# Mixture-of-experts kernel: the tile beyond three found and fetched one expert ahead, its first layer with x held still, and unread products moved around the last counts

## The chip, the cores and the metric

The kernel runs on one core of one Trainium2 chip. The metric is the device time of one execution in microseconds (us). An execution agrees with another of the same kernel within some 0.3%.

## What is computed

N = 1354 tokens of D = 512 values pass a graph convolution and then two loops of a feed-forward layer with E = 8 experts of F = 1024.

```python
x = x + adj @ (layernorm(x) @ gnn_weight) + bias
z0 = z = layernorm(x)
for _ in range(2):
    xn = rmsnorm(z) * norm_w
    combine = two best of 4 groups by softmax(xn @ w_macro.T),
              in each the better of its 2 experts by softmax(xn . w_micro)   # [T, 8], 2 entries per row
    h = silu(einsum('td,efd->tef', xn, w1))
    y = einsum('tef,edf->ted', h, w2)
    z = z + einsum('ted,te->td', y, combine)
x = x + z
```

## The kernel before

Tokens are padded to 11 tiles of 128. Each float32 product is made of three float32r products: every operand is split into a high part (a copy that rounds, by ScalarE, `split_hi`, line 499) and a low part (a subtraction, by VectorE, `lo`, line 879), and high*high, high*low and low*high are added up in PSUM.

After the convolution, which is not changed, each loop L has two parts.

**Routing.** Tiles are taken in NQ = 4 groups of three (the last has two). PE makes the logits of a tile (`logits`, line 700), VectorE ranks them (`route_a`) and leaves a mask. From the mask PE makes running counts with a triangle of ones: those of the first expert alone, spread over all partitions (`running`, line 711), and those of all 8 experts on 8 partitions (line 719). VectorE takes the first (`take_e0`, line 945, three instructions, one for each tile of 128 slots), and the second (`take_counts`, line 959), which is stored to DRAM. `found` turns counts into the row indices of the tokens of an expert. `idle(n)` issues n products that nobody reads, on W1, so that PE is busy while it waits.

**Experts.** Each of 8 experts has M = 3 tiles of 128 slots for its tokens. For expert k, POOL gathers the rows of z by index (`xin`) and their combine weights (`wsel`, line 424). VectorE scales them (line 1092), PE turns them (`turn_x`, line 663), ScalarE and VectorE split them into xT. PE makes the first layer in 8 blocks of 128 hidden rows by 384 slots (lines 814 to 816), ScalarE applies SiLU twice (lines 563, 564), VectorE subtracts (`h_lo`). Then come three output tiles of the second layer (lines 857 to 859). After output tile 0, PE turns tile 0 of the next expert's x; after output tile 1, tiles 1 and 2. VectorE takes each output tile times its weight (`take_y`, line 1127), and POOL adds it to DRAM by index (line 428). Between the layers, VectorE splits the next W1, four chunks, and scales the next x, one tile behind every chunk from the second on. Beside the first layer it splits W2 (`w2_lo`) and finds the next expert's rows by comparing its counts with slot numbers (`find`, line 1113, 1408 columns each).

An expert with over 384 tokens needs further tiles: each engine reads the number of such tiles so far from a small table in SBUF (`value_load`) and loops over `over(g)` between the two layers. With these inputs there is one such tile in all, in the fourth expert of the second loop. In `over`, VectorE counts and finds the rows (line 1182), POOL gathers them (`xin_ov`, `wsel_ov`), VectorE scales (line 1193), PE turns, and both layers follow: the first holds a 128x128 block of W1 still and moves 128 slots past it (lines 830 to 832), the second holds the hidden values still and moves 512 columns of W2 (lines 839 to 841).

The combine weights themselves are computed late: `combine` (lines 976 to 987) by VectorE beside the first expert's first layer, behind h_lo 2. SP then stores them (`wts` to DRAM), and only then can POOL gather any `wsel`.

Engines run their own instruction streams in order; waits are on semaphores. The order on VectorE around an expert is the order of the lines in the code below.

## Time and profile before

| | |
|---|---|
| time, median of 3 runs | 838.88 us (838.62 to 841.38) |
| profiled execution, its own time | 840.04 us |
| span of its trace | 838.2 us |
| PE busy | 782.9 us, 93% |
| VectorE busy | 527.0 us, 63% |
| ScalarE busy | 342.2 us, 41% |
| POOL busy | 245.5 us, 29% |
| mean granted clock of PE | 0.967 |

Busy time of an engine is what its instructions took. PE is TensorE's products, PEld its weight loads, DVE is VectorE, ACT ScalarE, POOL GpSimd, SP SyncE. The span goes from the first to the last instruction. The clock is given as a share of full speed: 1.00 is 2.4 GHz, 0.50 is 1.2 GHz. A number in brackets behind an instruction, with an arrow, is how long its engine was idle before it and what ended that.

### The profile page before, as it was taken

The numbers are of one execution on the slowest core, as the hardware profiler recorded it, in microseconds if no ns is written. First come the engines' busy times: TensorE is split into PE (matmuls) and PEld (weight loads), VectorE is DVE, ScalarE is ACT, GpSimd is POOL, SyncE is SP. The second block draws the span as 40 slices with busy tenths as digits, with TensorE's granted clock in tenths as the row PEclk, the third lists the DMA queues.
The fourth block names the chain that finished last, engine by engine and source line by source line (L and its number), as shares of the span: only waits on it lengthen the run. The fifth ranks groups of instructions, "written<-read, shape, count | busy, mean of one in ns | idle before, by whom it ended". The sixth has DMA issues, their size and how long they took to land.

```text
span 838.2 us, 11088 instructions
## 1 busy us (share of the span) xinstructions
PE 782.9 (93%) x4002; PEld 688.9 (82%) x4002; DVE 527.0 (63%) x956; ACT 342.2 (41%) x602; POOL 245.5 (29%) x177
## 2 busy tenths in 40 slices
PE   5999999889999999999999988999993999999995
PEld 4778788678989989899897868898893989889894
DVE  6837765658768686586845266686862058686641
ACT  4424433424446444454454433363451316344340
POOL 0000000105374553645534010534413022431502
PEclk9999999999999999999999979999995599999998
DMA  7655554727877978879777522757661046765313
GB/s 245 146 202 182 191 193 167 253 77 245 192 182 213 195 227 183 182 217 194 208 164 155 160 69 72 211 167 190 218 156 51 2 126 171 178 224 144 57 22 38
DMA packets 56671, 135.54 MB, mean 162 GB/s; under 512 B 13888, under 2 KB 13888, under 8 KB 56592
## 3 DMA queue, kind: packets, MB, share of 16 engines
q1 hardware_dynamic: 40592, 102.27, 36.0%
q0 software_dynamic: 16000, 32.23, 22.9%
q8 instruction: 48, 0.79, 0.4%
q14 instruction: 31, 0.25, 0.1%
HBM read 104.13 MB, written 30.35 MB: 160 GB/s over the span
## 4 chain that ended last, share of the span: by engine, by line
PE 73%; DVE 13%; DMA 5%; issue 3%; ACT 2%; POOL 1%; DVEq 1%; POOLq 0%; ACTq 0%; SPq 0%
PE h_ps L816 10%; PE h_ps L814 10%; PE h_ps L815 10%; PE y_ps L859 7%; PE y_ps L857 7%; PE y_ps L858 7%; DVE W L879 5%; PE y_ps L668 4%; PE xt_ps L663 4%; PE y_ps L670 4%; PE y_ps L669 4%; DMA xin<-z_rows,idx 2%; PE h_ps L700 2%; DVE hT L879 2%; DMA out<-y_out,idx_out 1%
## 5 line engine op out<-in xcount | busy, mean ns | idle before, releaser
L814 PE MATMUL h_ps<-area,W 128*128 128x384 f32 x512 | 171.4, 335 | 0.3 <-issue 0.3
L815 PE MATMUL h_ps<-area,W 128*128 128x384 f32 x512 | 171.3, 335 | 0.0
L816 PE MATMUL h_ps<-area,W 128*128 128x384 f32 x512 | 171.3, 335 | 0.0
L879 DVE TENSOR_TENSOR W<-raw,W 128x1024 fp32r<-128x1024 f32 (+1 forms) x132 | 157.1, 1204 | 19.3 <-ACT W L499 19.2
L499 ACT CAST W<-raw 128x1024 fp32r<-128x1024 f32 (+1 forms) x132 | 130.4, 1034 | 81.2 <-PE y_ps L859 78.8
L424 POOL DMA_INDIRECT xin<-z_rows,idx x48 | 61.1, 1273 | 328.1 <-DVE idx L934 318.0
L857 PE MATMUL y_ps<-W,hT 128*128 128x512 f32 x384 | 152.0, 396 | 0.0
L859 PE MATMUL y_ps<-W,hT 128*128 128x512 f32 x384 | 150.1, 391 | 0.0
L858 PE MATMUL y_ps<-W,hT 128*128 128x512 f32 x384 | 149.8, 390 | 0.0
L428 POOL DMA_INDIRECT out<-y_out,idx_out x48 | 79.1, 1648 | 129.4 <-DMA out<-y_out,idx_out 80.1
L563 ACT ACTIVATE tmp<-h_ps 128x384 f32<-128x384 f32 x128 | 63.0, 492 | 116.7 <-PE h_ps L816 116.1
L879 DVE TENSOR_TENSOR hT<-tmp,hT 128x384 fp32r<-128x384 f32 x128 | 71.2, 557 | 56.2 <-ACT hT L564 56.2
L814 PEld LDWEIGHTS h_ps<-area,W 128*128 128x128 f32 x512 | 96.4, 188 | 1.3 <-issue 0.7
L1127 DVE TENSOR_SCALAR y_out<-y_ps,wsel 128x512 f32<-128x512 f32 x48 | 35.9, 748 | 97.3 <-PE y_ps L859 97.3
L815 PEld LDWEIGHTS h_ps<-area,W 128*128 128x128 f32 x512 | 96.3, 188 | 0.6
L816 PEld LDWEIGHTS h_ps<-area,W 128*128 128x128 f32 x512 | 96.2, 188 | 0.0
L859 PEld LDWEIGHTS y_ps<-W,hT 128*128 128x128 f32 x384 | 72.1, 188 | 15.4
L858 PEld LDWEIGHTS y_ps<-W,hT 128*128 128x128 f32 x384 | 72.2, 188 | 14.0
L857 PEld LDWEIGHTS y_ps<-W,hT 128*128 128x128 f32 x384 | 72.2, 188 | 13.8
L499 ACT CAST area<-xt_ps 128x512 fp32r<-128x512 f32 x49 | 27.4, 589 | 131.3 <-PE xt_ps L663 131.3
L424 POOL DMA_INDIRECT wsel<-combine,idx x48 | 57.5, 1199 | 61.2 <-DMA combine<-wts 47.1
L1113 DVE TENSOR_SCALAR_CACHE_REDUCE junk<-cb,slot_f 128x1408 f16<-128x1408 f16 x42 | 70.2, 1672 | 0.0
(165 smaller groups left out, 1022.7 us busy)
## 6 DMA issues: line engine op xcount, KB each, us to landing
raw<-w SPq DMA_DIRECT2D x128, 512.0 KB, 5.2
raw<-adj_t SPq DMA_DIRECT2D x11, 704.0 KB, 4.4
z_rows<-zbuf SPq DMA_DIRECT2D x22, 256.5 KB, 3.2
cb<-counts SPq DMA_DIRECT2D x16, 352.0 KB, 5.7
raw<-x SPq DMA_DIRECT2D x11, 256.0 KB, 3.5
half<-x SPq DMA_DIRECT2D x11, 256.0 KB, 2.6
out<-half SPq DMA_DIRECT2D x11, 256.0 KB, 3.4
hT<-z_rows SPq DMA_DIRECT2D x11, 256.0 KB, 5.4
```

The source lines that it names most:

```text
L424: pool.indirect_dma_start(dst, None, rows, bass.IndirectOffsetOnAxis(ap=index, axis=0)).then_inc(ready, 16)
L428: pool.indirect_dma_start(rows, bass.IndirectOffsetOnAxis(ap=index, axis=0), src, None, compute_op=ALU.add).then_inc(ready, 16)
L499: act.copy(dst, src).then_inc(ready, 1)
L563: act.activation(tmp[:, fb % 2, :], h_ps[:, fb % 3, 0:MT], ACT.Silu)
L814: pe.matmul(dst, w1_part(0, kd, fb), xT[0][:, kd, :], start=(kd == 0), stop=False)
L815: pe.matmul(dst, w1_part(0, kd, fb), xT[1][:, kd, :], start=False, stop=False)
L816: mm = pe.matmul(dst, w1_part(1, kd, fb), xT[0][:, kd, :], start=False, stop=(kd == KD - 1))
L857: pe.matmul(dst, ah, w2_part(0, kf), start=(kf == 0), stop=False)
L858: pe.matmul(dst, ah, w2_part(1, kf), start=False, stop=False)
L859: mm = pe.matmul(dst, al, w2_part(0, kf), start=False, stop=(kf == KF - 1))
L879: dve.tensor_tensor(dst, src, hi.bitcast(F32), ALU.subtract).then_inc(ready, 1)
L1113: ins = dve.tensor_scalar(junk[:, t, :], cb[:, k % E % 3, :], slot_f[:, t:t + 1], 0.0, ALU.is_le, ALU.add, accum_out=cnt[:, 0, t:t + 1])
```

## The change

- **The tile beyond three, ahead.** `find_over` (VectorE) and `gather_over` (POOL) find and fetch the first 128 slots beyond three for the next expert, whether it has such a tile or not; `scale_over` scales them. For an expert after the first, `find_over` stands between `x_lo(k+1, 0)` and `take_y(k, 1)`, `gather_over` behind POOL's adds of output tile 0, and `scale_over` in front of the first layer. For the first expert of a loop they stand behind h_lo 3, behind the three wsel gathers, and behind h_lo 7. Inside `over`, the next tile is found, fetched and scaled at the end instead of the beginning.
- **Its first layer** holds the tile's x still (128 slots) and moves 512 columns of W1, in two halves; the SiLU'd halves are turned by PE, then split. Unread products stand between (5, 4 and 4).
- **Finding.** `find` for tile t leaves out the first t*128 counts. The first expert's index is made and fetched tile by tile (`found_e0`, semaphore s_idx0).
- **Counts.** `running_all` is a function of its own and can be issued apart from `running`; the order of takes on VectorE in the second loop changes. SP loads the count rows (`cb`) only after the first expert's x has landed.
- **combine** moves from behind h_lo 2 to behind h_lo 5 (of the loop's first expert). The first W2 split of the first loop moves in front of the scaling.
- **Unread products:** first loop 5, 10 and 7 where 4 and 24 stood; second loop 42 ahead (38) and 5, 8, 3 and 4 behind (20); between the first turns 3, 3, 5 (5, 5, 5).

```diff
@@ sync
+                for t in range(M):
+                    sp.wait_ge(s_xin[t], 16 * (E * L + 1))
                 for e in (1, 0, 2):
                     load_counts(e)
...
@@ gpsimd
+            def gather_over(L, k, start):
+                pool.wait_ge(s_oi, start + k)
+                pool.sem_inc(s_begun)
+                gather(xin_ov[:], zg[L], idx_ov[:, 0:1], s_ox)
+                gather(wsel_ov[:], wt[L], idx_ov[:, 0:1], s_ox)
...
-                pool.wait_ge(s_idx, first + 1)
                 for t in range(M):
+                    pool.wait_ge(s_idx0, M * L + t + 1)
                     gather(xin[:, t, :], zg[L], token(first, t), s_xin[t])
                 pool.wait_ge(s_wst, 16 * (L + 1))
...
                     k = first + e
+                    if e == 0:
+                        gather_over(L, k, start)
...
                     def over(g):
-                        pool.wait_ge(s_oi, g)
-                        pool.sem_inc(s_begun)
-                        gather(xin_ov[:], zg[L], idx_ov[:, 0:1], s_ox)
-                        gather(wsel_ov[:], wt[L], idx_ov[:, 0:1], s_ox)
                         pool.wait_ge(s_oyt, g)
...
                         pool.nop().then_inc(s_oend, 1)
+                        gather_over(L, k + 1, g)
...
                         add(out, idx_out[:, k % 3, t:t + 1], y_out[:, t, 0:D], s_oadd)
+                        if t == 0 and e + 1 < E:
+                            gather_over(L, k + 1, start)
...
@@ scalar, over
+                        for h in range(HALVES):
+                            act.wait_ge(s_oh, g * HALVES + (h + 1))
+                            act.activation(hid_ov[:, h * 512:(h + 1) * 512], h_ps[:, h, :], ACT.Silu
                                            ).then_inc(s_osilu, 1)
+                        for h in range(HALVES):
+                            act.wait_ge(s_oht, g * HALVES + (h + 1))
+                            split_hi(hT_ov[0][:, h * 512:(h + 1) * 512], over_bank(h), s_ohh)
...
@@ tensor
+            def running_all(L, q):
+                tiles = groups[q]
+                nt = len(tiles)
                 if NQ * L + q > 0:
                     pe.wait_ge(s_ct, NQ * L + q)
...
                         for q, tiles in enumerate(groups):
-                            if i == min(tiles[-1] + 4, n_tiles) and q < NQ - 1:
+                            if i == tiles[-1] + (2 if q == NQ - 2 else 3):
                                 running(L, q)
+                                if q < NQ - 2:
+                                    running_all(L, q)
+                    idle(5)
                     running(L, NQ - 1)
-                    idle(20)
+                    idle(8)
+                    running_all(L, NQ - 2)
+                    idle(3)
+                    running_all(L, NQ - 1)
+                    idle(4)
...
                     def over(g):
-                        pe.wait_ge(s_os, g)
+                        pe.wait_ge(s_os, g + k)
                         turn(xt_ps[:, 0, :], xin_ov[:, 0:D], s_ot)
+                        idle(5)
                         pe.wait_ge(s_oxl, g)
                         pe.wait_ge(s_hh, KF * (k + 1))
+                        for h in range(HALVES):
+                            product(h_ps[:, h, :], [([xT_ov[i][:, kd * P:(kd + 1) * P] for i in range(2)],
+                                                     [w1_half(i, kd, h) for i in range(2)]) for kd in range(KD)], s_oh)
                         pe.wait_ge(s_w2l, CH * (k + 1))
+                        for h in range(HALVES):
+                            pe.wait_ge(s_osilu, g * HALVES + (h + 1))
+                            turn(over_bank(h), hid_ov[:, h * 512:(h + 1) * 512], s_oht)
+                            idle(4, W2)
...
@@ vector
+            def found_e0(k, t):
+                step(dve.scalar_tensor_tensor(out=spill[:, t:t + 1], in0=cnt[:, NQ - 1, t:t + 1], scalar=float(TOK),
+                                              in1=slot_f[:, t:t + 1], op0=ALU.is_ge, op1=ALU.mult))
+                dve.tensor_tensor(idx[:, k % 3, t:t + 1], cnt[:, NQ - 1, t:t + 1], spill[:, t:t + 1], ALU.add
+                                  ).then_inc(s_idx0, 1)
...
-                ins = dve.tensor_scalar(junk[:, t, :], cb[:, k % E % 3, :], slot_f[:, t:t + 1], 0.0, ALU.is_le, ALU.add,
-                                        accum_out=cnt[:, 0, t:t + 1])
+                ins = dve.tensor_scalar(junk[:, t, t * P:], cb[:, k % E % 3, t * P:], slot_f[:, t:t + 1], float(t * P),
+                                        ALU.is_le, ALU.add, accum_out=cnt[:, 0, t:t + 1])
...
+            def find_over(k, start):
+                dve.wait_ge(s_oend, start)
+                step(dve.tensor_scalar(junk[:, 0, MT:], cb[:, k % E % 3, MT:], slot_f[:, M:M + 1], float(MT), ALU.is_le,
+                                       ALU.add, accum_out=cnt_ov[:]))
...
+                dve.tensor_scalar(idx_out_ov[:], idx_ov[:], pad_row[:, 0:1], None, ALU.min).then_inc(s_oi, 1)
+
+            def scale_over(k, start):
+                dve.wait_ge(s_ox, start * 32 + k * 32)
+                dve.scalar_tensor_tensor(out=xin_ov[:, 0:D], in0=xin_ov[:, 0:D], scalar=xin_ov[:, D:D + 1],
+                                         in1=w_norm[:], op0=ALU.mult, op1=ALU.mult).then_inc(s_os, 1)
...
                     for q in range(NQ):
                         tiles = groups[q]
+                        if q >= 1:
+                            take_e0(L, q - 1)
                         if q >= 2:
-                            take_e0(L, q - 2)
                             take_counts(L, q - 2)
                         route_a(L, q)
...
                         h_lo(k, fb)
                         if e == 0 and fb == 0:
                             tables(L)
-                        if e == 0 and fb == 2:
+                        if e == 0 and fb == 3:
+                            wait_counts(k)
+                            find_over(k, start)
+                        if e == 0 and fb == 5:
                             combine(L)
                     if e == 0:
-                        wait_counts(k)
-                        start = first_overflow(dve, L)
-                    step(dve.tensor_copy(slot_ov[:], slot_f[:, M:M + 1]))
+                        scale_over(k, start)
...
                     def over(g):
-                        dve.wait_ge(s_oend, g)
+                        dve.wait_ge(s_oxh, g)
+                        lo(xT_ov[1], xt_ps[:, 0, :], xT_ov[0], s_oxl)
+                        for h in range(HALVES):
+                            c = slice(h * 512, (h + 1) * 512)
+                            dve.wait_ge(s_ohh, g * HALVES + (h + 1))
+                            lo(hT_ov[1][:, c], over_bank(h), hT_ov[0][:, c], s_ohl)
+                        dve.wait_ge(s_oy, g)
+                        dve.tensor_scalar(y_ov[:, 0:D], xt_ps[:, 1, :], wsel_ov[:, e:e + 1], None, ALU.mult
+                                          ).then_inc(s_oyt, 1)
+
+                        dve.wait_ge(s_oend, g + 1)
                         dve.tensor_scalar(junk[:, 0, :], cb[:, e % 3, :], slot_ov[:, 0:1], 0.0, ALU.is_le, ALU.add,
                                           accum_out=cnt_ov[:]).then_inc(s_ostep, 1)
...
+                        scale_over(k + 1, g)
```

## Rows read from the trace of the kernel before

**Rows 1.** Busy time of each engine by stretch of the span, with clock and DMA share.

```profile
508.70:630.30 121.60, 120.77 (x636) 110.53 (x636) 87.00 (x141) 55.17 (x95) 42.13 (x31) 1.00 0.61 171
...
630.30:673.10 42.80, 29.20 (x125) 27.28 (x125) 6.77 (x19) 8.79 (x23) 7.74 (x8) 0.56 0.10 26
```

**Rows 2.** Timeline around the one tile beyond three: start us, us, engine, line.

```profile
629.99 0.34 PE L816 MATMUL h_ps<-area,W 128*128 128x384 f32 x1
...
632.81 1.68 DVE L1182 TENSOR_SCALAR_CACHE_REDUCE junk<-cb,slot_ov 128x1408 f16<-128x1408 f16 x1 [0.92 <-DVE slot_ov L1178]
...
639.23 0.94 POOL L424 DMA_INDIRECT wsel_ov<-combine,idx_ov  x1 [0.30 <-issue]
...
641.73 0.75 DVE L1193 SCALAR_TENSOR_TENSOR xin_ov<-xin_ov,w_norm 128x512 f32<-128x512 f32 x1 [6.53 <-DMA wsel_ov<-combine,idx_ov]
...
645.05 0.47 PE L830 MATMUL h_ps<-area,W 128*128 128x128 f32 x1 [1.40 <-DVE area L879]
...
673.11 0.39 PE L857 MATMUL y_ps<-W,hT 128*128 128x512 f32 x1
...
673.31 0.75 DVE L1202 TENSOR_SCALAR y_ov<-xt_ps,wsel_ov 128x512 f32<-128x512 f32 x1 [6.72 <-PE xt_ps L841]
...
674.90 1.79 POOL L428 DMA_INDIRECT out<-y_ov,idx_out_ov  x1 [34.73 <-DVE y_ov L1202]
```

**Rows 3.** Timeline of an ordinary expert, between its two layers.

```profile
595.42 0.39 PE L857 MATMUL y_ps<-W,hT 128*128 128x512 f32 x1
...
597.00 0.15 DVE L1178 COPY slot_ov<-slot_f 128x1 f32<-128x1 f32 x1
...
598.04 2.36 DVE L879 TENSOR_TENSOR W<-raw,W 128x1024 fp32r<-128x1024 f32 x2 [0.89 <-ACT W L499]
...
600.68 0.39 PE L859 MATMUL y_ps<-W,hT 128*128 128x512 f32 x1
...
601.16 0.66 PE L663 MATMUL xt_ps<-ident,xin 128*128 128x128 f32 x4
```

**Rows 4.** The chain that ended last, in order of time: start us, us, what.

```profile
824.34 4.90 DMA out<-y_out,idx_out
```

**Rows 5.** Timeline of the first expert of the first loop, engines DVE, POOL, PE.

```profile
186.44 0.18 DVE L976 TENSOR_REDUCE esum<-ex 128x11 f32<-128x44 f32 x1
...
188.26 0.25 DVE L987 TENSOR_TENSOR wts<-num,pick 128x88 f32<-128x88 f32 x1
...
191.66 0.95 POOL L424 DMA_INDIRECT wsel<-combine,idx  x1 [24.84 <-DMA combine<-wts]
...
199.73 0.39 PE L859 MATMUL y_ps<-W,hT 128*128 128x512 f32 x1
...
201.54 0.66 PE L663 MATMUL xt_ps<-ident,xin 128*128 128x128 f32 x4 [1.42 <-DVE xin L1092]
```

**Rows 6.** Stretches during and after a gap of PE: us, busy, clock, DMA share, GB/s.

```profile
172.00:174.50 2.50, 0.00 (x0) 1.00 0.34 131
...
176.00:177.40 1.40, 1.40 (x4) 0.50 0.00 0
...
178.20:180.00 1.80, 1.80 (x12) 0.98 0.00 0
```

**Rows 7.** Timeline of the first expert's last gather, first loop, POOL and DVE.

```profile
165.87 0.95 POOL L424 DMA_INDIRECT xin<-z_rows,idx  x1 [0.30 <-issue]
...
173.14 0.75 DVE L1092 SCALAR_TENSOR_TENSOR xin<-xin,w_norm 128x512 f32<-128x512 f32 x1 [3.11 <-DMA xin<-z_rows,idx]
```

**Rows 8.** Timeline of the counts in the second loop, engine DVE.

```profile
484.65 0.20 DVE L912 COPY lg<-h_ps 128x36 f32<-128x36 f32 x1 [2.19 <-PE h_ps L700]
...
486.12 0.65 DVE L945 TENSOR_SCALAR_CACHE_REDUCE junk<-h_ps,left,cnt 128x384 f16<-128x384 f32 x1
...
488.08 0.60 DVE L959 TENSOR_SCALAR CT<-xt_ps,carry 8x384 f16<-8x384 f32 x1
...
494.76 0.17 DVE L934 TENSOR_TENSOR idx<-cnt,spill 128x3 uint32<-128x3 f32 x1
```

More of the change, by code:

```diff
@@ L601, in _ @@
             root(n_tiles - 1, 1)
+            start = 1
             for L in range(LOOPS):
@@ L778, in turn_x @@
                 turn(xt_ps[:, t % 2, :], xin[:, t, 0:D], s_xt)
+            start = 1
             for L in range(LOOPS):
@@ L1143, in _ @@
                         dve.reciprocal(rrms[:, n:n + len(tiles)], rms[:, n:n + len(tiles)]).then_inc(s_rr, 1)
-                    take_e0(L, NQ - 2)
-                    take_counts(L, NQ - 2)
                 else:
@@ L1148, in _ @@
                 take_e0(L, NQ - 1)
-                found(first, cnt[:, NQ - 1, :])
+                if L > 0:
+                    take_counts(L, NQ - 2)
                 take_counts(L, NQ - 1)
@@ L1155, in _ @@
                                       ).then_inc(s_sum, 1)
+                    w2_lo(first, 0)
                 for t in range(M):
@@ L1214, in _ @@
                         x_lo(k + 1, 0)
+                        find_over(k + 1, start)
                     take_y(k, 1)
```

95 lines of the change are left out of this document (43 added, 52 removed).

## The prediction

> **What bounds the kernel now.** I read the page first, then the stretches, then the timeline of four places. In the stretches TensorE is busy in 120.8 of 121.6 us over four experts [rows 1]: expert work is bound by products, and nothing that other engines do there counts unless it makes PE wait. The exception is the one tile beyond three that these inputs need, in the fourth expert of the second loop: 42.8 us with the mean clock at 0.56 [rows 1]. PE issues the last first-layer product at 629.99 and the ordinary second layer starts at 673.11; between ordinary experts' layers there is no gap [rows 2, 3]. The tile costs 673.1 - 630.2 = 42.9 us: 12 us of finding and fetching, then 96 products of 128 columns at the lower clock, then 24 of 512.
>
> **The tile itself.** Found and fetched ahead, its rows are there when PE arrives. New chain, from 630.2: transposes and one eviction and one subtraction, first product at about 632.8 (before, the same hop took from 641.73 to 645.05, less the 0.75 us scaling, so 2.6) [rows 2]. 24 products of 512 columns: PE's pace on those is (600.68 - 595.42) / 23 = 0.229 us [rows 3], so 5.5 us, to 638.3. Then SiLU of the second half, its transposes and four unread products, 2.6 us, to 640.9; evictions and subtractions run beside these. 24 products of the second layer, 5.5 us, to 646.4. That is 26.7 us earlier than 673.1. Bounds: entering the loop may cost 1 us more; at half clock 11 us more.
>
> **But the tile's tail gets a new wait.** The vector code inside the tile now goes on: it waits until y was added, finds the next tile (there is none, it does so all the same), and waits for that gather before it scales. Behind it on VectorE stand the splits of the next W1, the scaling of the next x, and so PE's `turn_x` after one output tile. From the start T of the ordinary second layer: y_ov is taken at T + 0.2, POOL's add starts at T + 1.8 [rows 2]. A quiet add takes 4.9 us [rows 4]: T + 6.7. Finding takes 2.4 (632.81 with its four small followers), POOL starts 1.0 later, the second gather 1.25 behind the first, and its landing 2.5 (639.23 to 641.73) [rows 2]: T + 13.9. Scaling 0.75, two splits 2.4 and the scaling of x 0.75 [rows 2, 3], with some loop exit: T + 18.2. One output tile is T + 5.5, where PE turned x without a wait before. PE stands 12.8 us, and then runs some 4 us at the lower clock, 2.0 us lost (next part). Net for the tile: -26.7 + 14.8 = -11.9 us; bounds -13.5 (no clock loss) and -7 (an add under load, 3.7 more).
>
> **The same wait at each loop's first expert.** There `find_over` is put behind h_lo 3, `combine` moves from behind h_lo 2 to behind h_lo 5, and `scale_over` stands, unconditionally, behind h_lo 7. It waits for a gather that POOL issues only after `combine`, its store, and the three wsel gathers. In the first loop `combine` ran from 186.44 to 188.43 [rows 5]. Added ahead of it are one h_lo (0.5) and W2 split (1.2), find_over (1024 of 1408 columns of a 1.68 us count [rows 2], and four small ones: 2.0), two finds (1.6, 1.5) and two more h_lo (1.0): it ends 7.8 us later, at 196.2. The store's way to POOL took 191.66 - 188.43 = 3.2 us [rows 5]: 199.4. Five gathers at 1.25 each [rows 2]: the fifth starts at 204.4, lands 2.5 later at 206.9. Then scaling 0.75 with the table's load behind it, two splits, x's scaling: PE turns x at 211.0. It is through with its output tile at 199.96 and turned x at 201.54 before [rows 5]. So +9.5 us. The second loop has the same five rows and gives +9.7. All else on the page that PE could do meanwhile is behind `turn_x`.
>
> A PE left idle pays twice. Idle through 172.0 to 174.5, it was at 0.50 until 177.4 and at 0.98 from 178.2 [rows 6]: about 4 us at 1.2 GHz, 2.0 us of 2.4 GHz work lost. So each first expert costs +11.6; bounds 9.3 (the clock holds) and 16.4 (a landing as slow as the 7.3 us of [rows 7]). Both: +23.2. A quiet landing is what I take: the next experts' W2 is in by then and W1's loads wait behind the held VectorE.
> The Trainium skill (TensorE: Matmul & The Clock Gate, Part 1) says the same against this change: "the default state is throttled, and activity releases the throttle". By it all three new waits pay; without it the sum would be 6 us lower.
>
> **Ordinary experts.** The step behind the slot copy goes. VectorE started its W1 split 0.89 us after that copy ended (597.15 to 598.04) [rows 3]. The row names ScalarE's split as releaser; but in the tile the same 0.92 us follows the same copy, with the copy as releaser [rows 2]. So I read it as the table's value load standing behind a wait. Now it can run while h_lo 7 does, as it does on ScalarE. PE stood 601.16 - 600.91 = 0.25 us on that chain [rows 3]; 11 experts have it: -2.7 at best, 0 at worst; I take -2.0. Against it stand find_over (2.0) and scale_over (0.75) in each. find_over lies beside PE's second output tile, where take_y comes 0.8 later and nothing needs it. scale_over lies in the first layer, in which VectorE idled 2.7 us before h_lo 7 and now has 0.4 less to find. In the first loop its gather queues behind an add and may be up to 2 us late; the same slack covers it. Two POOL gathers, 2.5 us, lie in POOL's idle time. Without that cover each would cost up to 1 us, 11 in all.
>
> **Counts, first loop.** Each third of the first expert's rows is fetched as soon as found. The last gather starts 0.9 earlier than 165.87, and the count rows (1.1 MB) no longer share its way: it took 7.3 us to 173.14 [rows 7]. Quiet it took 3.75 at most (xin_ov's, issued 1.25 before wsel_ov's, was there at 641.73 [rows 2]): landed at 168.7, 4.4 us sooner. But fewer unread products leave PE idle from 164.7 to 167.5, as long as the gap in [rows 6], so the turns run slowly: I take -3.5 of up to -6, and at least -1.5.
> By the Trainium skill (DMA: Bandwidth & Descriptors, the SWDGE path) such a transfer is 2.0 us plus bytes over 436 GB/s, 2.6 us for these 256 KB, estimated; by that this term would be nearer -6 and the sum 2.5 us lower. The 7.3 us of the row shows that load counts.
>
> **Counts, second loop.** The running count of all experts for the second group now waits (s_ct) for take_counts of the first, which stands behind take_e0 of the second: one take 1.96, one take_counts 0.75 (488.08 to the next group's 488.9), 0.7 of latency: PE waits 3.1 us with the last tiles' logits behind it. The third group's logits reach VectorE at 484.65 [rows 8] + 3.1 + 0.9 of moved products = 488.6. From there: routing 1.4, count product 0.9, take 1.96, take_counts 0.75, routing 1.4, product 0.4, first third 0.95: 496.4, where the index was ready at 494.93 [rows 8]. The last gather starts 1.4 us later and lands about 1 us quicker. With a chance of the lower clock in the gap (+1.8): +1.0, bounds -1 and +5. The 4 more unread products ahead of loop two end at 466.2, before z arrives at 466.9: 0.
>
> **Sum.** -11.9 + 23.2 - 2.0 - 3.5 + 1.0 = +6.8 us. The profiled execution took 840.04 us (span 838.2), so 846.8; the median of three is 838.88, so 845.7 is what I predict: slower by 0.8%.
>
> **Rivals.**
> - Not held at the first expert: the fetch has landed when VectorE comes to it. Then both 11.6 fall away: 822.5 us. It decides in favour of faster once the two waits cost less than 16.4 together, 8.2 each. For it: VectorE is late itself there. Against: even with `combine` 7.8 us earlier POOL got its wsel only at 191.66 [rows 5], and five gathers and a landing are 7.5 us. 12%.
> - No tail wait behind the tile (only its gain counts): 845.7 - 14.8 = 831. Against it stands the order in the code. 12%.
> - Same steps, cheaper: the clock holds (-6), or gathers land faster: 836.4 to 841.4. 10%.
> - Dearer: the tile's products at the lower clock (+9 to +11), gathers under load (+3.3 each), routing at half clock: 851 to 866. The products do not do what the change says if the clock stays down. 16%.
> - The forecast, 841.5 to 851: 50%.
>
> Within 0.3% of 838.88 (836.4 to 841.4) is what a measurement cannot tell from no change. Slower 66%, same 10%, faster 24%. Range 830 to 858: outside lie the first rival and the far end of the dear one.
>
> **What would show it.** VectorE idle before xin_ov's scaling at each loop's first expert, released by wsel_ov's DMA, ending near S + 26.5 after that expert's first SiLU S; PE idle 10 to 12 us before the next `turn_x`; clock 0.5 for about 4 us thereafter. The tile: 512-column products at 0.229, second layer about 16 us after the first; then a PE gap of about 13 us. The first loop's first layer starting near 174. PE waiting on the counts step near 483. I am wrong if those gaps are under 8 us, or the tile keeps the lower clock.

## The result, and the profile after

The changed kernel takes 845.39 us (median of 15 runs, 843.38 to 846.78). The kernel before, timed beside it, takes 841.76 us (median of 15). One of those fifteen executions, 859.5 us, fell in a slower state and is left out of the ratio. The ratio is 1.0047, 95% interval 1.0035 to 1.0059: **slower by 0.47%, some 4.0 us** (the two medians differ by 3.6), more than the 0.3% that tells a change from none. I had said 845.7 us. Half of that closeness is luck: the difference I worked out was +6.8 us, on a median of 838.88 from three runs, and fifteen runs put the kernel before at 841.8.

The profiled execution took 845.16 us with a span of 843.3 us. PE was busy for 773.9 us (782.9 before), VectorE for 558.8 (527.0), POOL for 279.2 (245.5). So PE does 9 us less and the kernel is 5.1 us longer: new waits have taken more than the saved work.

Where the 5.1 us lie is read best from one mark that both kernels have: the first SiLU of an expert's first layer on ScalarE. S is that of a loop's first expert. Columns are us between marks, in the two profiled executions.

| stretch | before | after | difference | my term |
|---|---|---|---|---|
| start to S of loop one | 180.12 | 176.88 | -3.24 | -3.5 |
| first expert, loop one | 36.06 | 46.72 | +10.66 | +11.6 |
| six ordinary experts | 208.65 | 206.55 | -2.10 | (below) |
| last expert, loop two's start and counts | 86.23 | 87.90 | +1.67 | +1.0 |
| first expert, loop two | 35.34 | 46.65 | +11.31 | +11.6 |
| two ordinary experts | 69.40 | 68.82 | -0.58 | (below) |
| expert with the tile | 77.30 | 64.69 | -12.61 | -11.9 |
| three ordinary experts | 104.54 | 103.30 | -1.24 | all eleven: -2.0 |
| last expert to the end | 40.56 | 41.79 | +1.23 | 0 |
| sum | 838.20 | 843.30 | +5.10 | +6.8 |

**The tile.** Stretches of the changed kernel from the loop's first layer to the tile, over the tile, and behind it (us; busy time of PE, PEld, DVE, ACT, POOL; granted clock; DMA share; GB/s), which answer to [rows 1]:

```profile
515.60:647.30 131.70, 121.43 (x633) 111.69 (x634) 94.49 (x166) 55.03 (x95) 49.44 (x38) 0.96 0.59 169
647.30:664.40 17.10, 16.12 (x78) 13.15 (x77) 3.17 (x6) 7.40 (x11) 6.49 (x6) 1.00 0.18 48
664.40:683.00 18.60, 6.50 (x30) 5.21 (x28) 7.67 (x12) 0.00 (x0) 3.55 (x3) 0.79 0.24 57
```

The tile's 42.8 us at a clock of 0.56 have become 17.1 at 1.00. But in the four experts ahead PE now stands for 10 of 131.7 us (0.8 of 121.6 before), and behind the tile for 12 of 18.6. PE's timeline in the tile (start us, us):

```profile
647.88 0.60 PE L680 MATMUL xt_ps<-ident,xin_ov 128*128 128x128 f32 x4
...
650.61 0.50 PE L685 MATMUL h_ps<-W,area 128*128 128x512 f32 x1 [0.98 <-DVE area L908]
...
658.94 0.39 PE L870 MATMUL xt_ps<-W,area 128*128 128x512 f32 x1
...
664.40 0.39 PE L886 MATMUL y_ps<-W,hT 128*128 128x512 f32 x1
```

It has no wait for rows any more (before 12.2 us [rows 2]) and is through in 664.40 - 647.88 = 16.5 us; I had said 16.2.

**The tail.** VectorE, POOL and PE behind it:

```profile
664.60 0.75 DVE L1251 TENSOR_SCALAR y_ov<-xt_ps,wsel_ov 128x512 f32<-128x512 f32 x1 [5.09 <-PE xt_ps L872]
671.31 1.68 DVE L1255 TENSOR_SCALAR_CACHE_REDUCE junk<-cb,slot_ov 128x1408 f16<-128x1408 f16 x1 [5.95 <-POOLq L501]
...
678.37 0.75 DVE L1187 SCALAR_TENSOR_TENSOR xin_ov<-xin_ov,w_norm 128x512 f32<-128x512 f32 x1 [4.67 <-DMA wsel_ov<-combine,idx_ov]
679.03 2.35 DVE L908 TENSOR_TENSOR W<-raw,W 128x1024 fp32r<-128x1024 f32 x2
```

```profile
682.11 1.11 PE L680 MATMUL xt_ps<-ident,xin 128*128 128x128 f32 x4 [12.10 <-DVE xin L1135]
```

VectorE stands twice, 5.95 us for the add to land and 4.67 us for the fetch of a tile that doesn't exist, and the W1 splits stand behind it. With T = 664.40, PE turns x at T + 17.7 (said: T + 18.2) after 12.1 us idle (said: 12.8).

**The first expert of loop one**, POOL, VectorE and PE, which answer to [rows 5]:

```profile
195.67 0.95 POOL L435 DMA_INDIRECT wsel<-combine,idx  x1 [27.51 <-DMA combine<-wts]
...
200.69 0.95 POOL L435 DMA_INDIRECT wsel_ov<-combine,idx_ov  x1 [0.31 <-issue]
201.95 0.95 POOL L435 DMA_INDIRECT xin<-z_rows,idx  x1 [0.30 <-issue]
```

```profile
192.53 0.25 DVE L1030 TENSOR_TENSOR wts<-num,pick 128x88 f32<-128x88 f32 x1
...
203.17 0.76 DVE L1187 SCALAR_TENSOR_TENSOR xin_ov<-xin_ov,w_norm 128x512 f32<-128x512 f32 x1 [7.47 <-DMA wsel_ov<-combine,idx_ov]
...
206.57 0.75 DVE L1135 SCALAR_TENSOR_TENSOR xin<-xin,w_norm 128x512 f32<-128x512 f32 x1
```

```profile
207.37 1.11 PE L680 MATMUL xt_ps<-ident,xin 128*128 128x128 f32 x4 [10.43 <-DVE xin L1135]
```

The rows that I had named come as forecast: scaling at S + 26.3 (said: 26.5), PE's turn at S + 30.5 (said: 30.9), and as wide a gap in loop two (10.21 us). One more row counts, POOL's 201.95: x's own rows are fetched only behind the tile's. It comes back in the second experiment. The clock in and behind this gap, to be set beside [rows 6]:

```profile
203.00:207.00 4.00, 0.00 (x0) 0.00 (x0) 3.46 (x4) 0.00 (x0) 3.19 (x3) 0.50 0.61 150
207.00:211.00 4.00, 3.63 (x11) 3.06 (x12) 4.00 (x6) 0.59 (x1) 3.39 (x3) 0.52 0.98 325
211.00:215.00 4.00, 4.00 (x19) 3.23 (x19) 2.96 (x8) 0.00 (x0) 3.39 (x3) 1.00 0.91 271
```

**The counts.** In loop one the gathers are issued no earlier than before (166.76 against 165.87, and 0.85 us of that lie ahead of the first logits), but the last one lands 3.7 us behind its issue, where it took 7.3 [rows 7]. POOL's first gather of the kernel before, then POOL of the changed kernel:

```profile
163.05 1.24 POOL L424 DMA_INDIRECT xin<-z_rows,idx  x1 [161.67 <-DVE idx L934]
```

```profile
164.03 1.14 POOL L435 DMA_INDIRECT xin<-z_rows,idx  x1 [162.66 <-DMA z_rows<-zbuf]
...
166.76 1.40 POOL L435 DMA_INDIRECT xin<-z_rows,idx  x1 [0.30 <-issue]
```

```profile
170.48 0.75 DVE L1135 SCALAR_TENSOR_TENSOR xin<-xin,w_norm 128x512 f32<-128x512 f32 x1 [0.79 <-DMA xin<-z_rows,idx]
```

In loop two PE waits for `take_counts`, as said, and then runs 12 us at the lower clock, which I had not said. PE, VectorE, then stretches. The second loop's logits start 4.5 us later than before, so 494.68 answers to 484.65 of [rows 8] plus 5.5, where I had said 4.0 (3.1 of wait and 0.9 of moved products):

```profile
490.55 0.69 PE L740 MATMUL xt_ps<-upto,mask 128*8 128x384 bf16 x3 [2.81 <-DVEq L1004]
```

```profile
494.68 0.20 DVE L941 COPY lg<-h_ps 128x36 f32<-128x36 f32 x1 [4.25 <-PE h_ps L717]
```

```profile
487.00:491.00 4.00, 1.19 (x10) 0.66 (x9) 2.62 (x9) 0.67 (x3) 0.00 (x0) 0.96 0.02 0
491.00:495.00 4.00, 4.00 (x19) 3.65 (x18) 0.28 (x2) 1.21 (x3) 0.00 (x0) 0.50 0.01 2
495.00:499.00 4.00, 4.00 (x20) 3.58 (x18) 1.50 (x9) 2.99 (x6) 0.00 (x0) 0.50 0.06 0
499.00:503.00 4.00, 3.69 (x12) 2.67 (x13) 3.55 (x18) 0.00 (x0) 0.00 (x0) 0.50 0.00 0
```

### The profile page after: what moved, and what is told of

It is laid out like the page before. It is cut to its first block, busy times and chain, and to the rows that moved or that the text cites. A ratio compares the mean times of both kernels' runs of the same rounds, so it can differ in the third digit from the quotient of the medians.

```text
span 843.3 us, 11085 instructions
## 1 busy us (share of the span) xinstructions
PE 773.9 (92%) x3941; PEld 679.9 (81%) x3941; DVE 558.8 (66%) x1054; ACT 340.5 (40%) x590; POOL 279.2 (33%) x209
## 4 chain that ended last, share of the span: by engine, by line
PE 78%; issue 9%; DVE 6%; DMA 3%; POOL 2%; ACT 1%; POOLq 0%; DVEq 0%; SPq 0%; ACTq 0%
PE y_ps L887 10%; PE y_ps L886 10%; PE y_ps L888 10%; PE h_ps L849 9%; PE h_ps L847 9%; PE h_ps L848 9%; PE y_ps L685 4%; PE y_ps L687 4%; PE y_ps L686 4%; PE xt_ps L680 4%; PE y_ps L698 2%; PE h_ps L717 2%; DVE W L908 2%; DMA wsel_ov<-combine,idx_ov 1%; POOL xin L435 1%
## 5 line engine op out<-in xcount | busy, mean ns | idle before, releaser
L435 POOL DMA_INDIRECT xin<-z_rows,idx x48 | 62.9, 1311 | 324.4 <-DMA z_rows<-zbuf 162.7
L886 PE MATMUL y_ps<-W,hT 128*128 128x512 f32 x384 | 153.9, 401 | 0.0
L888 PE MATMUL y_ps<-W,hT 128*128 128x512 f32 x384 | 151.4, 394 | 0.0
L887 PE MATMUL y_ps<-W,hT 128*128 128x512 f32 x384 | 151.4, 394 | 0.0
L439 POOL DMA_INDIRECT out<-y_out,idx_out x48 | 81.5, 1698 | 99.1 <-DMA out<-y_out,idx_out 50.8
L888 PEld LDWEIGHTS y_ps<-W,hT 128*128 128x128 f32 x384 | 72.9, 190 | 15.7
L886 PEld LDWEIGHTS y_ps<-W,hT 128*128 128x128 f32 x384 | 73.4, 191 | 14.3 <-DVE hT L908 0.2
L887 PEld LDWEIGHTS y_ps<-W,hT 128*128 128x128 f32 x384 | 73.2, 191 | 14.2
L435 POOL DMA_INDIRECT wsel<-combine,idx x48 | 59.5, 1239 | 68.4 <-DMA combine<-wts 54.4
L1157 DVE TENSOR_SCALAR_CACHE_REDUCE junk<-cb,slot_f 128x1408 f16<-128x1408 f16 (+2 forms) x42 | 64.7, 1540 | 0.0
```

Source lines behind the costliest of these rows:

```text
L435: pool.indirect_dma_start(dst, None, rows, bass.IndirectOffsetOnAxis(ap=index, axis=0)).then_inc(ready, 16)
L439: pool.indirect_dma_start(rows, bass.IndirectOffsetOnAxis(ap=index, axis=0), src, None, compute_op=ALU.add).then_inc(ready, 16)
L886: pe.matmul(dst, ah, w2_part(0, kf), start=(kf == 0), stop=False)
L887: pe.matmul(dst, ah, w2_part(1, kf), start=False, stop=False)
L888: mm = pe.matmul(dst, al, w2_part(0, kf), start=False, stop=(kf == KF - 1))
L1157: ins = dve.tensor_scalar(junk[:, t, t * P:], cb[:, k % E % 3, t * P:], slot_f[:, t:t + 1], float(t * P), ALU.is_le, ALU.add, accum_out=cn ...
```

## Experiments

Times are medians; the kernel before stood at 841.7 to 842.3 us in these runs. Ratios are to it, with 95% intervals; where a run is set against the changed kernel, it is against 845.39 us. The mark table above was made for each; start to S alone varies from 175.8 to 179.9 us between kernels that do the same up to there, so single terms are read from the marks behind it. These scatter too, between kernels that do the same in a stretch: the first expert takes 46.5 to 48.0 us in loop one and 46.2 to 47.5 in loop two, the expert with the tile 64.6 to 66.3, the way into loop two 87.4 to 89.0 (once 92.2). A difference of a microsecond in one of these four shows nothing by itself.

**`combine` back.**

```diff
+                        if e == 0 and fb == 2:
+                            combine(L)
                         if e == 0 and fb == 3:
                             wait_counts(k)
                             find_over(k, start)
-                        if e == 0 and fb == 5:
-                            combine(L)
```

> One part undone in the changed kernel: `combine` back behind h_lo 2, everything else as changed. Theory A (the wait of each loop's first expert comes from `combine` being later, which shifts the store, POOL's wsel, xin_ov, wsel_ov and x gathers): `combine` ends near S + 8.3, wsel starts 3.2 later, wsel_ov lands near S + 19.4, about where h_lo 7 is done (S + 18.8); x for the next expert is gathered 7.3 us earlier, and PE turns x near S + 23.2 in place of S + 30.5. That is 7.3 us per loop, and up to 1.8 more each if the clock holds: 827 to 831 us against 845.4. Rival B (the unconditional `scale_over` and find_over themselves hold VectorE, wherever `combine` stands): the turn stays near S + 30 and the time at 845.

830.36 us (829.69 to 830.58), ratio 0.9866 (0.9826 to 0.9906): 15.0 us less than the changed kernel. POOL's gather of x and PE's turn, loop one (S = 175.82):

```profile
194.68 0.95 POOL L435 DMA_INDIRECT xin<-z_rows,idx  x1 [0.30 <-issue]
```

```profile
200.31 1.11 PE L680 MATMUL xt_ps<-ident,xin 128*128 128x128 f32 x4 [4.43 <-DVE xin L1135]
```

The turn comes at S + 24.5, in loop two at S + 22.3. The first experts take 41.5 and 37.0 us in place of 46.7, so 5.2 of loop one's 10.7 us come back and 9.7 of loop two's 11.3. Theory A holds for some two thirds of the loss in all and for half of it in loop one, from one line moved by three blocks. I had expected the turn at S + 23.2.

**`scale_over` out of the way.**

```diff
-                    if e == 0:
-                        scale_over(k, start)
...
+                    if e == 0:
+                        scale_over(k, start)
                     take_y(k, 0)
```

> One statement moved in the changed kernel: the first expert's `scale_over` goes behind the four W1 splits and the scalings of x (these inputs have no tile in a first expert). Theory A (the wait is POOL's queue behind `combine`): x of the next expert is gathered at S + 25.1, behind wsel_ov, and lands 3.5 us later, S + 28.6, so PE still cannot turn before about S + 29.4 in place of S + 30.5: 1.1 us per loop, 843 us. Rival B, which is how my prediction told it (VectorE is held by `scale_over`, and with that gone the splits and scalings run at once): the turn comes at S + 21.4 as in the kernel before, 9.1 us and 1.8 of clock per loop, 823.5 us.

848.2 us (7 runs), ratio 1.0076 (1.0049 to 1.0104): no gain at all, not even the 2 us that theory A gave it. VectorE, loop one (S = 179.90):

```profile
198.69 2.39 DVE L908 TENSOR_TENSOR W<-raw,W 128x1024 fp32r<-128x1024 f32 x2
209.42 0.75 DVE L1135 SCALAR_TENSOR_TENSOR xin<-xin,w_norm 128x512 f32<-128x512 f32 x1 [8.33 <-DMA xin<-z_rows,idx]
```

```profile
210.22 1.11 PE L680 MATMUL xt_ps<-ident,xin 128*128 128x128 f32 x4 [10.26 <-DVE xin L1135]
```

The two splits are now done at once, and VectorE waits 8.3 us for x instead. The turn comes at S + 30.3 (S + 30.5 in the changed kernel). So two chains reach the scaling of x within a microsecond of each other: through `scale_over` and the splits it starts at S + 29.7 in the changed kernel, and x's own gather, which POOL issues behind wsel and the tile's rows, all behind `combine`, lets it start at S + 29.5 here. To take away the one that the profile names is worth nothing. That this kernel is 2.8 us above the changed one I can't explain from the trace: start to S (+3.0 us in its profiled execution) is a part that it shares with the changed kernel.

**No next tile.** `over` ends with y_ov: its find, gather and scaling are left out, so one tile per expert at most is served.

```diff
-                        dve.wait_ge(s_oend, g + 1)
-                        dve.tensor_scalar(junk[:, 0, :], cb[:, e % 3, :], slot_ov[:, 0:1], 0.0, ALU.is_le, ALU.add,
...
-                        scale_over(k + 1, g)
```

> Left out of the changed kernel: finding, fetching and scaling a further tile at the end of a tile (none follows here, so no more than one tile per expert is served). Theory A (the tail wait is VectorE held until the add has landed and the empty tile is fetched): PE turns x right after its first output tile, near T + 5.5 in place of T + 17.7, no gap, and the clock does not fall: 12.2 + 1.8 = 14.0 us, 831.4 us. Rival B (the W1 splits or POOL's queue behind the add make PE wait all the same): a gap of 5 us or more stays and less than 8 us come back.

832.82 us (831.1 to 836.04), ratio 0.9888 (0.9847 to 0.9929): 12.6 us less. VectorE and PE behind the tile:

```profile
668.92 0.75 DVE L1250 TENSOR_SCALAR y_ov<-xt_ps,wsel_ov 128x512 f32<-128x512 f32 x1 [5.09 <-PE xt_ps L871]
669.59 2.35 DVE L907 TENSOR_TENSOR W<-raw,W 128x1024 fp32r<-128x1024 f32 x2
```

```profile
674.16 0.60 PE L679 MATMUL xt_ps<-ident,xin 128*128 128x128 f32 x4
```

The splits follow y_ov at once and PE has no gap. The expert with the tile takes 50.92 us in place of 64.69: 13.8 us less, 14.0 expected. (Its profiled execution lost 4.3 us on the way into loop two, which the median doesn't show.)

**PE busy in the wait.**

```diff
                         if e + 1 < E:
+                            if e == 0 and t == 0:
+                                for _ in range(40):
+                                    pe.matmul(lg_ps[:], W2[:, 0, 0:P], W2[:, 0, 0:512], start=True, stop=True)
```

> Added to the changed kernel: 40 unread products of 512 columns (0.229 us each, 9.2 us) ahead of PE's wait for the second expert's x in each loop, into a free bank. They lie inside the 10.3 us wait. Theory A (the wait costs its length and then some 4 us at 1.2 GHz): the turn stays at S + 30.5, the granted clock stays near 1.0 behind it, and each loop gets back 1.8 us: 841.8 us. Rival B (the clock after the gap costs nothing, since VectorE's splits and scalings set the pace there): same time within 1 us, 845.

843.3 us (12 runs), ratio 1.0024 (1.0005 to 1.0044): 2.1 us less. The stretch behind the gap:

```profile
207.00:211.00 4.00, 4.00 (x20) 3.38 (x21) 4.00 (x6) 0.59 (x1) 2.99 (x2) 1.00 0.95 332
```

The clock stays at 1.00. The turn stays at S + 30.75, and from the turn to the next expert's SiLU it takes 14.64 us in place of 16.23, in loop two 14.64 in place of 16.44. So the lower clock behind a gap costs 1.6 to 1.8 us by these two kernels. In the eight kernels of this document whose gap is about as long (9.9 to 11.5 us) and not filled, the same way takes 15.9 to 17.3 us, 16.6 on average: the cost lies between 1.2 and 2.6 us, and my 2.0 is its middle. In the marks both loops together give 3.1 us back, in the medians 2.1, where theory A had 3.6.

**Order of the counts, and the gap filled.** In the second loop's routing:

```diff
-                        if q >= 1:
-                            take_e0(L, q - 1)
                         if q >= 2:
                             take_counts(L, q - 2)
+                        if q >= 1:
+                            take_e0(L, q - 1)
```

> Two calls on VectorE swapped in the changed kernel, in the second loop's routing: `take_counts` of a group goes ahead of `take_e0` of the next one. PE's wait ahead of the second group's running count of all experts (2.81 us in the changed kernel, with the clock at 0.50 from there to 503) is then gone. Theory A (the wait and the low clock that follows it cost the second loop both parts): the gap goes (2.8 us), the light products behind it keep 1.0 (some 3.7 us more), and the first expert's first SiLU of the second loop comes 4 to 6.5 us earlier: 839 to 841.5 us against 845.4. Rival B (only the wait counts, the clock there costs nothing since VectorE sets the pace): 2.8 us, 842.6. Rival C (neither, the z rows' column of 1/rms and the gathers set the pace): 845.

And, alone, with the order as changed:

```diff
                                 running(L, q)
+                                if q == 1:
+                                    idle(12)
```

> Added to the changed kernel: 12 unread products of 512 columns (2.7 us) just ahead of that same wait in the second loop, order of VectorE unchanged. PE's wait stays as long but is filled. Theory A: the running count still starts near 490.6 on the changed kernel's time line, but the clock stays at 1.0 behind it, and the index is ready some 3.7 us earlier: 841.7 us. Rival B (the clock there costs nothing): 845. With the run of the swap this splits the loss into wait and clock.

The swap: 840.88 us (12 runs), ratio 0.9981 (0.9964 to 0.9998), 4.5 us less. The filling: 843.46 us, ratio 1.0024 (1.0011 to 1.0038), 1.9 us less. The running count on PE and a stretch behind it, of the swap (it has no wait any more), then of the filling. In these kernels loop one ended 2.8 and 2.5 us later, so 490.49 and 493.05 answer to 487.7 and 490.6 of the changed kernel:

```profile
490.49 0.49 PE L740 MATMUL xt_ps<-upto,mask 128*8 128x384 bf16 x3
```

```profile
492.00:496.00 4.00, 4.00 (x35) 3.79 (x34) 3.33 (x17) 3.36 (x8) 0.00 (x0) 1.00 0.04 2
```

```profile
493.05 0.49 PE L740 MATMUL xt_ps<-upto,mask 128*8 128x384 bf16 x3
```

```profile
495.00:499.00 4.00, 4.00 (x33) 3.71 (x33) 2.90 (x14) 3.33 (x8) 0.00 (x0) 1.00 0.06 0
```

From the last SiLU of loop one to S of loop two it takes 80.96 us with the swap and 84.84 with the filling, 87.90 in the changed kernel. So in the marks the low clock cost 3.1 us and the wait 3.9, where theory A had 3.7 and 2.8. The medians give 1.9 and 2.6: by them alone the filling, at 843.5, lies halfway between theory A's 841.7 and rival B's 845, and the marks decide for A. The kernel before took 86.23: with the wait gone, the rest of the change is a gain of some 5 us there, which this one wait had turned into a loss.

**Count rows at once.**

```diff
-                for t in range(M):
-                    sp.wait_ge(s_xin[t], 16 * (E * L + 1))
                 for e in (1, 0, 2):
```

> Undone in the changed kernel: the rows of counts are loaded at once again, without waiting for the first expert's x. Theory A (they share the way with the gathers and lengthen the last landing, 7.3 us in the kernel before against 3.7): PE's first layer starts 2 to 3.5 us later in the first loop and about 1 us later in the second: 848.4 to 849.9 us. Rival B (the gain of the first loop comes from the earlier first gather and the turns alone, the landing is not touched by the rows): 845.

852.44 us (6 runs), ratio 1.0127 (1.01 to 1.0155): 7.0 us more, twice what I gave it. VectorE, loop one:

```profile
174.64 0.75 DVE L1133 SCALAR_TENSOR_TENSOR xin<-xin,w_norm 128x512 f32<-128x512 f32 x1 [4.65 <-DMA xin<-z_rows,idx]
```

The last gather, issued at 166.87, takes 7.8 us to land (3.7 in the changed kernel), and PE comes to its products from a longer gap: S is at 182.78, 5.9 us later, and 2.9 above the latest S of all kernels that have the two lines. In loop two nothing moves (88.09 us against 87.90). Without these two lines, which keep 1.1 MB of count rows out of the gathers' way, S would be later than in the kernel before (180.12): they are all of loop one's gain.

**A step back in front of the table.**

```diff
+                    step(dve.tensor_copy(spare[:], slot_f[:, M:M + 1]))
                     start = overflow(dve, L, e, start, over)
```

> Put back into the changed kernel: a copy of one column with a wait for its end ahead of VectorE's look into the table at each expert (into a tile that nothing reads). Theory A (that wait kept VectorE from taking its table entry while it still stood before the last subtraction, and gave PE a stall of 0.25 us per ordinary expert): SiLU to SiLU of ordinary experts goes from 34.43 back to 34.75 us, 12 of them: 3.8 us, 849.2 us. Rival B (the shorter counts of the finds gave the 0.33 us): 845 to 845.5, steps of 34.43.

854.75 us (5 runs), ratio 1.0153 (1.0127 to 1.0179): 9.4 us more. VectorE in the step's kernel, then at the same place of the changed kernel:

```profile
240.29 0.56 DVE L909 TENSOR_TENSOR hT<-tmp,hT 128x384 fp32r<-128x384 f32 x1 [1.15 <-ACT hT L584]
240.76 0.15 DVE L1268 COPY spare<-slot_f 128x1 f32<-128x1 f32 x1
241.80 2.36 DVE L909 TENSOR_TENSOR W<-raw,W 128x1024 fp32r<-128x1024 f32 x2 [0.89 <-ACT W L519]
```

```profile
239.07 0.56 DVE L908 TENSOR_TENSOR hT<-tmp,hT 128x384 fp32r<-128x384 f32 x1 [1.15 <-ACT hT L583]
240.03 2.36 DVE L908 TENSOR_TENSOR W<-raw,W 128x1024 fp32r<-128x1024 f32 x2 [0.41 <-ACT W L518]
```

From the subtraction to the split it takes 1.51 us with the step and 0.96 without, and the eleven ordinary experts take 34.77 us each (34.42 without, 34.78 in the kernel before). Theory A holds for these 3.8 us. The remainder of the 9.4 us stands in the first experts (+1.9 and +0.9), the tile's expert (+1.7) and the way into loop two (+1.3), each at the upper end of the scatter of its stretch or just above it. The step stands there too. In the first experts it delays PE's turn, which comes at S + 31.6 and S + 31.2 where the other kernels with the late `combine` have it at S + 29.9 to 30.9. The rest of the remainder stays open.

**The old products in the tile.** All but the finding and fetching ahead goes back to 96 products of 128 columns and the old activations (the lines with a minus in the change's `over` of PE, ScalarE and VectorE).

> Undone in the changed kernel: the tile's products. It is still found and fetched ahead, but its first layer runs again as 96 products of 128 columns with W1 held still, and its activations as before. Theory A (those products were slow in the kernel before only because PE came to them from a wait of 12 us, at 0.214 us each and a granted clock of 0.50; at full clock they take half of that, 10.3 us): the tile takes 2.7 + 10.3 + 5.5 = 18.5 us in place of 16.5, the time is 847.4. Rival B (a stream of so small products does not keep the clock): the clock falls inside the tile, up to 20.5 us for the first layer, and the time is 853 to 857.

852.09 us (6 runs), ratio 1.0101 (1.0049 to 1.0152). PE and a stretch inside the tile:

```profile
650.78 0.60 PE L681 MATMUL xt_ps<-ident,xin_ov 128*128 128x128 f32 x4
```

```profile
655.13 0.27 PE L866 MATMUL h_ps<-area,W 128*128 128x128 f32 x1
655.24 0.28 PE L864 MATMUL h_ps<-area,W 128*128 128x128 f32 x1
```

```profile
655.00:658.00 3.00, 3.00 (x29) 3.00 (x29) 0.58 (x2) 1.10 (x6) 2.39 (x3) 1.00 0.36 94
```

```profile
669.84 0.39 PE L889 MATMUL y_ps<-W,hT 128*128 128x512 f32 x1
```

The products take 0.11 us each at a clock of 1.00; in the kernel before, behind the 12 us wait, 0.214 us at 0.50. The tile takes 669.84 - 650.78 = 19.1 us. So of the 26.4 us that the tile became shorter, 2.5 are the new layout and 24 are the rows being there: the wait, and the clock that the wait had cost. Rival B's mechanism is out. But the median is 6.7 us above the changed kernel, near rival B's 853 and not at theory A's 847.4, and the tile's expert gives 3.5 of them; the rest lies scattered (one 1.2 us stall of PE at 754.78 that is not released by anything in the profile, 1 us on the way into loop two) and stays open.

**The version that the runs point to.** `combine` back, `take_counts` first, and:

```diff
                     def over(g):
+                        dve.wait_ge(s_oend, g)
+                        dve.tensor_copy(wsel_ov[:], wsel_nx[:])
+                        dve.tensor_copy(idx_ov[:], idx_nx[:])
+                        dve.tensor_copy(idx_out_ov[:], idx_out_nx[:]).then_inc(s_ostep, 1)
                         dve.wait_ge(s_oxh, g)
                         lo(xT_ov[1], xt_ps[:, 0, :], xT_ov[0], s_oxl)
+                        dve.wait_ge(s_ostep, g * 4 + 1)
+                        dve.tensor_scalar(junk[:, 0, :], cb[:, e % 3, :], slot_ov[:, 0:1], 0.0, ALU.is_le, ALU.add,
+                                          accum_out=cnt_ov[:]).then_inc(s_ostep, 1)
...
-                        dve.wait_ge(s_oend, g + 1)
...
                         scale_over(k + 1, g)
...
+                    if e == 0:
+                        start = overflow(dve, L, e, start, over, lambda: scale_over(k, start),
+                                         lambda: dve.nop().then_inc(s_os, 1))
...
-                    if e == 0:
-                        gather_over(L, k, start)
...
                             gather(xin[:, t, :], zg[L], token(k + 1, t), s_xin[t])
+                        if e == 0:
+                            gather_over(L, k, start)
```

The next tile's x, weights and indices have buffers of their own (`xin_nx`, `wsel_nx`, `idx_nx`, `idx_out_nx`); it is found beside the tile's products and POOL fetches it ahead of the tile's add. In a loop's first expert the scaling is done only in the branch that has a tile.

> The version that the runs point to, for any number of tiles: the changed kernel with `combine` back behind h_lo 2; in the first expert POOL fetches the tile's rows behind those of the next x, and VectorE scales them only where there is a tile; inside a tile the next one is found and fetched beside the tile's products into buffers of its own, so that nothing waits for the tile's add; `take_counts` ahead of `take_e0`. From the runs of the parts: 845.4 - 15.0 (combine) - 12.6 (tail) - 4.5 (counts) = 813.3, and about 2 us more for the rest of the hold at the two first experts: 811; with the clock held through all of it up to 3 us less. I expect 808 to 813 and PE's turn near S + 22.3 in the first experts. Rival B (the gains overlap, since x's gather or the splits become the bound at the same places): 815 to 820.

806.83 us (806.0 to 808.74), ratio 0.957 (0.9526 to 0.9613): 35 us faster than the kernel before, 38.6 faster than the changed one. PE's turns in the first expert of loop one and behind the tile:

```profile
200.01 0.95 PE L687 MATMUL xt_ps<-ident,xin 128*128 128x128 f32 x4 [2.86 <-DVE xin L1142]
```

```profile
646.68 0.60 PE L687 MATMUL xt_ps<-ident,xin 128*128 128x128 f32 x4
```

That is S + 22.9 in loop one; in loop two it is S + 20.6 (0.60 us idle); no gap behind the tile. From the gains of the parts it would be 813.3 us; it is 6.5 us below that, and below the 808 that I gave as the least. Rival B is out, and the surplus is not fully traced. Part of it stands in the first experts, where the turn comes 1.6 and 1.7 us earlier than with `combine` moved alone: once `combine` is early, the scaling that holds VectorE and the tile's rows ahead of x's on POOL do cost something. Which of the two is not shown. These inputs have one tile beyond three, so what a second one costs here is not measured.

**Filling what is left.** 12 unread products ahead of the second expert's turn in both loops, as in the run with 40; then, in another kernel, 10 there in loop one alone and 14 more behind loop one's last count.

> The same with 12 unread products of 512 columns (2.7 us) ahead of PE's wait for the second expert's x in each loop. Theory A (a gap of 2 to 3 us there still drops the clock for some 3 us): 1 to 1.8 us less in each loop, so 2 to 3.5 us below the run without them. Rival B (so short a gap leaves the clock up): the same or up to 1 us more, since 12 products are about as long as the gap.

The first of the two: 807.89 us (6 runs), ratio 0.9583 (0.9539 to 0.9627): no gain. Loop one's first expert got shorter (38.39 us for 39.16), loop two's longer (37.14 for 35.75): there the gap had been 0.6 us.

> The version of the run before last (806.8 us) with unread products in the first loop alone: 14 more in front of PE's wait for the first expert's x (a gap of 3.4 us there) and 10 in front of the second expert's (a gap of 2.9 us). In the second loop, where the gaps were 1.3 and 0.6 us and the clock stayed at 1.00, none. Theory A (a gap of 3 us or more is what drops the clock): the way from the first turn to the first SiLU shortens from 8.4 to the 7.5 us of the second loop, and the first expert's from 39.2 to 38.4 us: 1.7 us less, 805.1 us. Rival B (the filling delays the turn by as much as the clock gives): 806.8 within 0.5.

The second: 805.97 us (803.78 to 807.72), ratio 0.9567 (0.9542 to 0.9592). From the first turn to S 8.11 us (8.44 without, 7.5 said), the first expert 38.44 (39.16 without). The medians differ by 0.9 us with ranges that overlap, and the marks by 0.3 and 0.7, no more than such stretches scatter: that the filling gains anything is not shown.

## Why the prediction came out, and where its steps were off

- **The tile** (-26.7 said, -26.4 found) and its **tail** (+14.8 with the lost clock said, 13.8 by the run without it; PE idle 12.8 said, 12.1 found): right in mechanism and size. What I didn't see is how little the new products have to do with it. I priced them right at 0.229 us but never asked what the old ones would take at full clock.
- **The first experts** (+11.6 each said, +10.66 and +11.31 found): right in size, within half a microsecond in the times that it named, and incomplete in its cause. I made the held VectorE carry all of it. The scaling moved away gives nothing, since x's gather stands in POOL's queue behind the same `combine`. My first rival ("the fetch has landed when VectorE comes to it") priced an unheld VectorE at 11.6 us for each loop. Nothing came of it without an earlier `combine`, and with one 5.2 and 9.7.
- **The clock behind a gap** (2.0 us said): 1.2 to 2.6 in sixteen gaps, 2.0 on average. The run with the filled gap shows it: the same wait, PE kept active, the clock at 1.00 behind it. The Trainium skill (TensorE: Matmul & The Clock Gate, Part 1) says that activity is what releases the throttle; this trace agrees at this gap (0.52 behind it unfilled, 1.00 filled). In the second loop's routing the clock stayed at 0.50 though the profile has PE busy.
- **Ordinary experts** (-2.0 of up to -2.7 said, -3.9 found for eleven): the step was the right one and mis-sized. I took PE's stall of 0.25 us at the turn for all of it, and not even that for each; an expert gained 0.36 (34.42 for 34.78), and the step put back takes 0.35 of it away. Why it is more than the stall stays open.
- **Counts, loop one** (-3.5 said, -3.24 in the marks): the sum fits, one part of it failed. "The last gather starts 0.9 earlier" did not happen: the index is ready in time, but POOL waits for the last store of z rows (its first gather is released by z_rows, and not by the index as in the kernel before). The landing gave more in its place: without the two SP waits S comes 5.9 us later. The last gather took 3.7 us with its way free and 7.8 with the count rows beside it. The Trainium skill (DMA: Bandwidth & Descriptors, Anatomy of one DMA) puts such a transfer at an estimated 2.6 us; the measurement decides, and my 3.75 from the rows was the better price.
- **Counts, loop two** (+1.0 said, bounds -1 and +5; +1.67 in the marks, +2.0 without the ordinary gain that lies in it): the step that fell short is "a chance of the lower clock in the gap (+1.8)". It was no chance, and it cost 3.1 us, since PE stayed at 0.50 for 12 us and not for 4. The wait itself I gave as 3.1 us, though its three terms make 3.4; it measured 2.81.
- **The end** (+1.23): the last adds landed later by that much with the same products ahead of them (25.49 us from the last SiLU mark to the second output tile's taking, 25.48 before). But it goes with the change: all thirteen kernels that have it take 41.8 to 42.5 us there, against 40.56 in the one trace of the kernel before. I had it at nothing, and the cause stays open.

Said +6.8, found +5.1 in the spans and +4.0 in the runs. The first experts came 1.2 us cheaper, the ordinary ones 1.9 and the tile 0.7; against these stand 0.9 of both counts and 1.2 of the end, which makes the 1.7 us between the sums. Of these differences only the ordinary experts' and the end's are clear of the scatter of the marks.

## What to carry to other kernels

When a late producer feeds several queues, the wait that the profile names is only the one that ended last; price the next one in line before moving the waiting instruction, and move the producer instead. A prefetch that is waited for unconditionally, or started at the end of a loop body, sits on the path even when there is nothing to fetch; put the wait inside the branch that uses it, and give the next item its own buffers. And when a slow stretch follows a wait, ask first what the same instructions take at full clock: here nine tenths of what the tile became shorter came from the wait in front of it being gone, and one tenth from the new layout.

## What the runs showed of the hardware that I had not expected

- After a wait of 2.8 us PE's granted clock stayed at 0.50 from 491 to 503 us, though the profile has PE busy in every microsecond of 491 to 499: what it did there were transposes, running counts, products of 12 columns and two unread products a tile. The same work, entered without the wait, ran at 1.00 throughout.
- 96 products of 128 columns, each with a weight load of its own, kept the clock at 1.00 at 0.11 us each, once PE came to them at full clock.
- Three broadcast loads of 352 KB, the first issued 0.5 us ahead of the last 256 KB gather, made its landing 7.8 us instead of 3.7. In the second loop of the same kernel they came 1.7 us behind that gather (516.22 for 514.55) and cost nothing.
- One column's copy and a wait for it (0.15 us busy) cost VectorE 0.55 us each time. The kernel was 9.4 us longer with it, of which 3.8 are traced to the ordinary experts.
